# Two mixtures of experts: padded bias product, two experts ahead, a multiplication in halves, three zero products removed

**Profile.** The page is one execution under the profiler, slowest core; times in us unless marked ns, Lnnn a source line. Parts: engine busy times, 40 slices in busy tenths (PEclk is TensorE's granted clock), DMA queues, the critical chain, the costliest instruction groups (busy, mean ns, idle before and its releaser), DMA issues.

```text
span 99.3 us, 2159 instructions; the slowest of 8 cores (97.6 to 99.3 us)
## 1 busy us (share of the span) xinstructions
PE 89.0 (90%) x814; PEld 66.4 (67%) x814; DVE 53.0 (53%) x167; ACT 35.3 (36%) x95; POOL 17.0 (17%) x49
## 2 busy tenths in 40 slices
PE   5996779979999999998977995899998889999990
PEld 2363347459999999993523382598654449999990
DVE  0312348717743224446385667257798338876781
ACT  5017528123122221161114120167875138543320
POOL 6201283825000000002040502212100020000000
PEclk9999999999998889999999999999999999999999
DMA  2899999999999995999981000000000000000000
GB/s 36 119 274 273 358 332 322 319 339 361 357 312 386 370 245 139 272 337 357 363 324 50 3 0 0 0 3 0 7 0 7 0 0 0 10 0 0 0 0 26
DMA packets 3666, 15.63 MB, mean 157 GB/s; under 512 B 556, under 2 KB 1220, under 8 KB 3016
## 3 DMA queue, kind: packets, MB, share of 16 engines
q1 hardware_dynamic: 3656, 15.50, 48.8%
HBM read 15.43 MB, written 0.07 MB: 156 GB/s over the span
## 4 chain that ended last, share of the span: by engine, by line
PE 64%; DVE 11%; DMA 9%; ACT 5%; POOL 4%; issue 3%; SPq 2%; DVEq 0%; POOLq 0%
PE low L272 34%; PE high L272 23%; DMA rwk<-in_rwk 9%; PE high L280 2%; SPq L233 2%; DVE yT L890 2%; PE high L285 1%; POOL rs L755 1%; DVE st L858 1%; ACT mixw L640 1%; PE low L280 1%; DVE xc L884 1%; PE high L472 1%; DVE mv L861 1%; ACT xT L620 1%
## 5 line engine op out<-in xcount | busy, mean ns | idle before, releaser
L272 PE MATMUL low<-yT,w 128*128 128x128 f32 x192 | 26.6, 285 | 0.5 <-DVE yT L890 0.5
L272 PEld LDWEIGHTS low<-yT,w 128*128 128x128 f32 x192 | 24.3, 199 | 1.4 <-DVE yT L890 1.2
L280 PE MATMUL high<-zero 128*128 128x512 bf16 x61 | 18.9, 421 | 1.0 <-POOL zero L757 1.0
L272 PE MATMUL high<-w,h 128*128 128x128 f32 x128 | 18.2, 281 | 0.0
L272 PEld LDWEIGHTS high<-w,h 128*128 128x128 f32 x128 | 16.3, 196 | 0.3
L755 POOL TENSOR_TENSOR rs<-mv,half 128x1 f32<-128x1 f32 x9 | 5.2, 582 | 47.1 <-DVE mv L861 47.1
L280 PEld LDWEIGHTS high<-zero 128*128 128x128 bf16 x61 | 6.3, 110 | 7.1 <-issue 3.4
L665 ACT ACTIVATE s<-low 128x512 f32<-128x512 f32 x8 | 4.8, 597 | 17.0 <-PE low L272 17.0
L979 DVE TENSOR_TENSOR h<-s,low 128x512 f32<-128x512 f32 x8 | 5.5, 688 | 9.7 <-PE low L272 8.4
L740 ACT ACTIVATE h<-low,att 128x128 f32<-128x128 f32 x21 | 7.1, 367 | 7.4 <-PE low L272 7.3
L620 ACT ACTIVATE xT<-high 128x128 f32<-128x128 f32 x8 | 2.2, 276 | 14.0 <-PE high L285 13.9
(11 more groups left out here) (228 smaller groups left out, 118.2 us busy)
## 6 DMA issues: line engine op xcount, KB each, us to landing
w<-in_w SPq DMA_DIRECT2D x8, 768.0 KB, 17.4
w<-in_w SPq DMA_DIRECT2D x4, 1024.0 KB, 19.4
att<-in_att SPq DMA_DIRECT2D x1, 1689.5 KB, 28.1
dec<-in_dec SPq DMA_DIRECT2D x1, 653.5 KB, 9.6
zT<-in_zT SPq DMA_DIRECT2D x1, 514.0 KB, 5.3
z<-in_z SPq DMA_DIRECT2D x1, 512.0 KB, 8.2
last_row<-in_att SPq DMA_DIRECT2D x1, 512.0 KB, 27.2
norms<-in_norms SPq DMA_DIRECT2D x1, 384.0 KB, 24.7
```

What stands on the lines that cost most here:

```text
L272: return pe.matmul(out, lhsT, rhs, start=start, stop=stop, skip_group_check=True)
L280: pe.matmul(bank[b], zero_bf, zeros, start=True, stop=True)
```

**Timings so far.**

| what | before |
|---|---|
| time, median of 3 | 101.23 us (101.15 to 102.65) |
| profiled execution, its own time | 100.98 us |
| span of its slowest core | 99.3 us (cores 97.6 to 99.3) |
| granted TensorE clock, that core | 0.985 of full |
| busy: PE, DVE, ACT, POOL | 90%, 53%, 36%, 17% |
| chain that ended last: PE, DVE, DMA, ACT, POOL | 64%, 11%, 9%, 5%, 4% |

**Computes.**

```python
# x: (32, 32, 128); six blocks, each adds to x what it makes of layernorm(x)
x = x + L0_xattn(ln(x)); x = x + L0_attn(ln(x))
# first mixture: 1 shared and 7 routed experts, the best 2 routed ones, width 512
def swiglu(flat, gate_w, up_w, down_w):
    return silu(flat @ gate_w.T) * (flat @ up_w.T) @ down_w.T
out = swiglu(flat, shared_gate, shared_up, shared_down)
for e in range(7):
    out = out + combine[:, e:e + 1] * swiglu(flat, routed_gate[e], routed_up[e], routed_down[e])
...
# attention with pairs: rotations of unit pairs beside the usual dot products
helical = einsum('bhpsc,bhptc->bhst', qn, kn) / p
attn = softmax(0.5 * dot + 0.5 * helical)
...
# second mixture: 16 experts, the best 3, width 256
hidden = relu(einsum('btd,edh->bteh', x, W1) + b1)
expert_out = einsum('bteh,ehd->bted', hidden, W2) + b2
return einsum('bte,bted->btd', gate_topk, expert_out)
```

**Change tried.** It does five things. The up products of the second mixture run 2 experts ahead and not 3, with 4 hidden buffers for 5. The tile of b2 and the turned gates have 128 rows, of which 112 are zero, and the transpose of the gates is 128x128. GpSimd writes the zeros at the start, and the transfer of b2 waits for them. The last expert's multiplication in the first mixture is two instructions of 256 columns, and the third piece of its down product waits for the second of them. The three zero products between the pair products are gone.

```diff
-AHEAD = 3
+AHEAD = 2
...
-        mb2 = sb("mb2", [NE1, D])
+        mb2 = sb("mb2", [P, D])
...
-        gate0, gate1 = sb("gate0", [P, NE0 - 1]), sb("gate1", [P, NE1])
-        gateT = sb("gateT", [NE1, P])
+        gate0, gate1 = sb("gate0", [P, NE0 - 1]), sb("gate1", [P, P])
+        gateT = sb("gateT", [P, P])
...
-            load("mb2", mb2[:, :], d["mb2"])
+            sp_.wait_ge(b2_zeros, 1)
+            load("mb2", mb2[0:NE1, :], d["mb2"])
...
                 for f in range(NF0):
+                    if e == NE0 - 1 and f == NF0 // 2:
+                        pe.wait_ge(m0_h, NE0 + 1)
                     last = mm(bank[4 + e % 2][:, 0:D], chunk(h0[e % 2], f), chunk(w0[:, e, :], 2 * NF0 + f),
...
             rots(1)
-            idle_behind_residual()
             dots(1)
             place_values(3).then_inc(h_v, 1)
-            idle_behind_residual()
             pe.wait_ge(h_dot, 3)
             rots(2)
-            idle_behind_residual()
             rots(3)
...
-                    pe.transpose(bank[7][0:NE1, P:2 * P], gate1[:, :], ident).then_inc(m_gT, 1)
+                    pe.transpose(bank[7][:, P:2 * P], gate1[:, :], ident).then_inc(m_gT, 1)
...
-                    act.activation(gateT[:, :], bank[7][0:NE1, P:2 * P], ACT.Copy).then_inc(m_gTs, 1)
+                    act.activation(gateT[:, :], bank[7][:, P:2 * P], ACT.Copy).then_inc(m_gTs, 1)
...
+            pool.memset(mb2[:, :], 0.0).then_inc(b2_zeros, 1)
+            pool.memset(gate1[:, :], 0.0).then_inc(gate_zeros, 1)
...
-                dve.tensor_tensor(h0[e % 2][:, :], s0[e % 2][:, :], bank[2 + e % 2], ALU.mult).then_inc(m0_h, 1)
+                parts = (slice(0, FF0),) if e < NE0 - 1 else (slice(0, FF0 // 2), slice(FF0 // 2, FF0))
+                for part in parts:
+                    dve.tensor_tensor(h0[e % 2][:, part], s0[e % 2][:, part], bank[2 + e % 2][:, part], ALU.mult).then_inc(m0_h, 1)
...
-            gates(1, NE1, gate1[:, :])
+            dve.wait_ge(gate_zeros, 1)
+            gates(1, NE1, gate1[:, 0:NE1])
```

More of the change, by code:

```diff
@@ L185, in build @@
         a_scores, a_probs, a_out, ban_ready = (sem("a_" + n) for n in ("scores", "probs", "out", "ban"))
+        b2_zeros, gate_zeros = sem("b2_zeros"), sem("gate_zeros")
         d1_ready, y1k_ready, eps_scaled = sem("d1_ready"), sem("y1k_ready"), sem("eps_scaled")
@@ L468, in place_values @@
                 return mm(bank[7][:, P * b:P * b + P], spots[:, b, :], dense[:, 2, :])
-            def idle_behind_residual():
-                pe.matmul(bank[6], zero_bf, zeros, start=False, stop=False, skip_group_check=True)
             def rots(g):
```

**Estimate beforehand.** In the changed stages, TensorE's nearly back-to-back passes, with DVE between two of them, were taken as the bounding chain. Gains of 0.2 + 0.15 + 0.25 + 0.28 = 0.9 us turn 101.2 into 100.4 us, range 99.9 to 101.0.

**Effect.** The edit saved 0.76% of the run time.

| what | before | after |
|---|---|---|
| time, median of 20 runs each | 101.56 us (100.89 to 102.65) | 100.72 us (100.20 to 101.42) |
| ratio after to before | | 0.9924, 95% interval 0.9895 to 0.9953 |
| profiled execution, its own time | 100.98 us | 100.52 us |
| span of the slowest core | 99.3 us (core 6) | 98.8 us (core 3) |

The kernel is 0.76% faster, 0.77 us by the ratio (0.48 to 1.07 us by its interval). In one later comparison a die had a lowered granted clock in every run of both kernels, so no ratio of it is used, and its traces are read on undisturbed cores.

A forecast was written before the change was run, and what follows sets the result against it.

The forecast's parts named there:

- The sum: Whole kernel: four gains, 0.2 + 0.15 + 0.25 + 0.28 = 0.9 us, take 101.2 to 100.4 us.
- The halves: End of the first mixture: halving the last 0.69 us multiplication removes TensorE's wait in the last down products, gain 0.2 us.
- The zero products, in the stage: Pair products: DVE idles only 0.15 us before reducing the last scores, so at most 0.15 of 1 us removed is gained.
- The zero products, in the time: Pair products: removing three zero products was counted as up to 0.15 us off the kernel's time.
- the strongest way to a slower end: Before the last rotations: idle TensorE's clock falls to 1.2 GHz, giving about 103.5 us; slower by over 2% had chance 0.02.
- The start of the second mixture: First twelve up passes, 1.90 us busy, should take about 1.5; a down product fills the second, larger wait, gain 0.25 us.
- The biases: Second mixture's 16-row product: 0.42 us to the next becomes 0.22, plus 0.08 estimated for the wait before, gain 0.28 us.

**Why the prediction was right in its sum, and wrong in three of its terms.**

**The sum.** Forecast were 0.9 us less and 100.4 us. Measured were 100.72 us and a ratio of 0.9924, 0.77 us less (0.48 to 1.07 by the interval). The main cause is what was named, four waits on the one chain through all engines. At a full clock they are worth 0.21 us (last multiplication in halves), 0.24 (zero products), 0.22 (start of the second mixture) and 0.38 (biases), 1.05 us together and more than forecast. That is 0.28 us above the 0.77 measured, though just inside the interval. Most of it is given back by a cause that the forecast knew and took to be rare: without the zero products TensorE's granted clock falls to 1.2 GHz for some 3 us on single cores, here called a fall. Taking 0.7 us off each core with a fall shortens the slowest span by some 0.17 us in the mean. In a later comparison of the same two kernels (ratio 0.9938) the slowest span was 0.62 us shorter in the mean than before, and the same reckoning makes it 1.02, close to the sum of the four. The gain of the halves isn't seen on the four cores that were the slowest in this comparison, as the next paragraph says. The interval is too wide to size what is left. So two errors of opposite sign met near the forecast, and that it came so near is luck.

**The halves: 0.2 us forecast, 0.21 measured.** The last down product of the first mixture starts on the first half of the multiplication. With the halves in the kernel before, the last two down products took 1.78 us instead of 1.99. In the comparison of the whole change, four of the eight cores had a lower granted clock there (0.81, sixteen up passes in 2.31 us, not 1.95). On them these products took 2.00 to 2.01 us before and 1.91 to 2.14 after, as the clock came back at different moments, and one of the four was the slowest core in all 20 executions of the changed kernel. So the forecast's size holds at a full clock, and this comparison got little or nothing of it.

**The zero products, in the stage: at most 0.15 us forecast, 0.24 measured. This step failed.** It took the 0.15 us of idle time noted before DVE's reduction of the last scores for the most that could be won. But DVE starts a free instruction before the one ahead of it has ended. The subtraction of 0.42 us and the reduction behind it are 0.34 us apart when nothing holds the second, and were 0.58 us apart when the scores came late. The difference of the starts, 0.24 us, is the gain. The rest held: about 1 us of products went and a quarter of it was won, since the last rotations wait for DVE. With the third zero product kept and two gone, the whole 0.24 us was there (4.84 us from the residual's product to that reduction, for 5.08).

**The zero products, in the time: forecast as a gain, measured as none. This step failed too.** The fall of the clock was named as the strongest way to a slower end, and a slower end was given 2 in 100. It came in about one in six core executions of the changed kernel: in 25 of 160, later in 18 of 90, and in none of the 136 or 184 of the kernel before beside two of the experiments. Where it came, a core's work behind the first mixture took 0.7 us longer (50.47 for 49.74 us, granted clock 0.50 from the last rotations on, for some 3 us), not the 3.1 us between the forecast's 100.4 and 103.5, since much of that stretch is zero products and waits. The kernel's time is that of the slowest of eight cores, so a fall on one core is enough: in 5 of 20 executions the slowest core was one with the fall. With the three zero products removed and nothing else, the kernel kept its time (ratio 0.9995, 0.9972 to 1.0018), with the lower clock in 11 of 96 core executions. With the third alone put back into the changed kernel, where TensorE has to wait in any case, none of 48 had it, and the kernel was 1.0% faster than before (ratio 0.9899, 0.9858 to 0.9940) and not 0.76%. That the absence of this product brings the fall is shown, by six executions with it and eight of twelve with a fall without the three. That putting it back makes the whole change faster is what the spans say, while the two ratios' intervals overlap. How the chip decides on it, and why it takes one core and spares its neighbour under the same instructions, is not.

**The start of the second mixture: 0.25 us forecast, 0.22 measured.** The fourth up product waited for the second expert's chunks to leave their bank, and a down product now fills this wait. That is all that two experts ahead brings: three ahead, with only the first down product moved ahead of the fourth up product, the mixture took 15.61 us, against 15.81 before and 15.58 two ahead (the biases' gain added back).

**The biases: 0.28 us forecast, 0.38 measured. This term was too small.** The 16-row product was priced at 0.20 us up to the start of the next one, and the wait before it at 0.08, and both are there. The border behind it reaches further: the product that follows a narrow one took 0.55 us and not 0.45. With the padding alone the stretch went from 1.50 to 1.12 us, and the kernel was 0.56% faster (0.30 to 0.82). The 16-row product computed twice added 0.22 us, the price of two full passes, so the cost is that of the two changes between 128 rows and fewer. It was the largest of the four parts. The Trainium skill, "TensorEngine Tiling (Array Packing)", section "Key Properties", says that a change of tiling mode drains TensorE; the traces here agree, with 0.38 us for a change there and back, and with a weight load that starts with its product instead of 0.11 us ahead.

**What to carry to other kernels.**

A filler product that stands in a wait that stays is free (here 4.84 us with it and without it) and may be what holds the clock: take out the fillers that delay work, keep those that only fill a gap, and look at the granted clock of every core in many executions, since one profile can miss a fall that comes in one of six core executions. Read a gain on a chain from the starts of two instructions that both kernels have, on the same core, and not from an idle entry or a busy time, as neither holds the overlap of neighbours. A product over fewer than 128 rows amid full ones cost 0.38 us here for its two borders, at 16 rows as at 64; pad it with zero rows, or put narrow products one behind the other.

**What the runs showed of the hardware that was not expected.**

- One zero product of 0.39 us busy decided whether every core kept 2.4 GHz: without it TensorE waits 0.30 us before the last rotations, behind pair products over 32 or 64 rows, and in 11 of 96 and 25 of 160 core executions the clock then fell for some 3 us. With it, none of 48 fell. The zero products behind the last rotations did not prevent it: at the lower clock the first three of them took 1.46 us busy instead of 0.82.
- The border costs the same for 16 and for 64 rows: 1.50 and 1.51 us over the same stretch, and 1.12 us with 128. A transpose to 16 output rows, which contracts over all 128, costs none: 0.11 us to the next product, as to 128 rows. A second narrow product behind the first pays only its passes, 0.22 us.
- At a full clock a core's work behind the first mixture repeats to 0.04 us from core to core, and from one comparison to the next. There were two exceptions, each by a single `pow` on GpSimd of 0.71 us and not 0.55: core 6 of the kernel before, whose stretch was 50.78 us, and one core of the kernel with the halves and the reordered start (50.57 us), both 0.17 above their neighbours.
- In the first comparison every core, before and after, had a mean grant of 0.84 to 0.88 between 26 and 36 us, with TensorE busy throughout, and in the other comparisons most had 1.00. The kernel before took 26.0 to 27.1 us there between the transposes of the third and the fourth layernorm; kernels with the same first mixture took 24.64 to 24.72 later, at a full clock. The medians of the kernel before were 101.56 and 99.10 us.
